# Decoder attention: GpSimd's order of work within a step

### Which function is being tuned?

```python
def _attention(x, wq, wk, wv, wo, cos, sin, causal_bias):   # 16 query heads, 4 key heads, HD = 64, s = 1024, b = 2
    q = (x @ wq).reshape(b, s, NH, HD).transpose(0, 2, 1, 3)
    k = (x @ wk).reshape(b, s, NKV, HD).transpose(0, 2, 1, 3)
    v = (x @ wv).reshape(b, s, NKV, HD).transpose(0, 2, 1, 3)
    q = q * c + _rot_half(q) * sn
    k = k * c + _rot_half(k) * sn
    ...
    scores = jnp.einsum('bhqd,bhkd->bhqk', q, k) / jnp.sqrt(jnp.asarray(HD, x.dtype))
    attn = jax.nn.softmax(scores + causal_bias, axis=-1)
    out = jnp.einsum('bhqk,bhkd->bhqd', attn, v)
    return out.transpose(0, 2, 1, 3).reshape(b, s, NH * HD) @ wo

for l in range(L):
    h = _attention(_rms(x, ln1_w[l]), wq[l], wk[l], wv[l], wo[l], cos, sin, causal_bias)
    x = jnp.clip(x + h, -100.0, 100.0)
    h = _moe(_rms(x, ln2_w[l]), wr[l], wg[l], wu[l], wd[l])        # 8 experts, 2 of them for each token
    x = jnp.clip(x + h, -100.0, 100.0)
```

### What does the change do?

Within a step GpSimd's order was: mask, scaling of a finished pair's heads, rotations, addition. It becomes: mask, rotations, addition, scaling. GpSimd also waits for one more semaphore in front of an expert's weight split in the second half of the layer.

```diff
                 if v >= SPLITS:
+                    pool.wait_ge(m.s_gate, FCH * (v - SPLITS + 1))
                     pool.wait_ge(m.s_up, FCH * (v - SPLITS + 1))
...
                 if s < STEP_COUNT and is_diagonal(s):
                     mask(s)
-                for n in units_at(s):
-                    if MAIN_UNITS[n][0] == "denominators":
-                        store(MAIN_UNITS[n][1])
                 for r in ropes_at(s - SIN_LAG):
                     sines(pool, m, plan, r)
                 if 0 <= s - ADD_LAG < STEP_COUNT and STEPS[s - ADD_LAG][1] > 0:
                     add(s - ADD_LAG)
+                for n in units_at(s):
+                    if MAIN_UNITS[n][0] == "denominators":
+                        store(MAIN_UNITS[n][1])
```

### Where does the old version spend its time?

The page is one execution under the profiler, slowest core; times in us unless marked ns, Lnnn a source line. Parts: engine busy times, 40 slices in busy tenths (PEclk is TensorE's granted clock), DMA queues, the critical chain, the costliest instruction groups (busy, mean ns, idle before and its releaser), DMA issues. The chain is left out here.

```text
span 3301.1 us, 54446 instructions
## 1 busy us (share of the span) xinstructions
PE 2979.9 (90%) x18920; PEld 1713.2 (52%) x18920; DVE 2229.6 (68%) x4574; ACT 1628.2 (49%) x2159; POOL 1590.9 (48%) x1618
## 2 busy tenths in 40 slices
PE   6776775999999999999999989999989999999998
PEld 3213212544555874545547755455468654455587
DVE  7436334788786566796885657968946578878654
ACT  3793792545554325455543345555443354555531
POOL 0000003767766127587663246776642276776611
PEclk9898896999999999999999999999999999999999
DMA  2000002001100112011000110010001200110011
GB/s 59 2 5 8 2 5 75 18 17 30 27 8 14 39 33 62 14 24 30 11 17 25 47 52 18 23 28 18 11 20 49 57 19 17 30 24 11 4 39 45
DMA packets 87086, 85.50 MB, mean 26 GB/s; under 512 B 17824, under 2 KB 64032, under 8 KB 86816
## 3 DMA queue, kind: packets, MB, share of 16 engines
q1 hardware_dynamic: 86816, 82.02, 9.6%
HBM read 36.35 MB, written 2.10 MB: 12 GB/s over the span
## 5 line engine op out<-in xcount | busy, mean ns | idle before, releaser
L1089 ACT ACTIVATE probs<-banks 128x1024 f32<-128x1024 f32 (+1 forms) x512 | 496.1, 969 | 463.1 <-PE banks L1188 409.3
L1009 POOL TENSOR_TENSOR prob_sum<-prob_sum,probs 128x512 f32<-128x512 f32 (+2 forms) x512 | 597.8, 1168 | 16.2 <-POOL prob_sum L1009 15.6
L875 DVE TENSOR_TENSOR prob_sum<-prob_sum,probs 128x512 f32<-128x512 f32 (+2 forms) x512 | 488.0, 953 | 117.2 <-PE banks L1208 39.8
L1208 PE MATMUL banks<-probs,values 128*64 128x512 f32 (+3 forms) x2560 | 496.9, 484 | 0.0
L527 DVE TENSOR_REDUCE earlier<-banks 128x1 f32<-128x512 f32 x512 | 328.7, 683 | 127.9 <-PE banks L721 127.4
L1016 POOL TENSOR_TENSOR mixed<-mixed,recip 128x512 f32<-128x512 f32 x128 | 177.4, 1386 | 387.4 <-ACT recip L625 382.0
L721 PE MATMUL banks<-k_hi,q_hi 64*128 64x512 f32 (+3 forms) x1536 | 288.7, 395 | 48.8 <-issue 16.0
L1178 PE MATMUL banks<-q_hi,k_hi 64*128 64x512 f32 (+2 forms) x1536 | 293.6, 405 | 35.5 <-PEq L400 15.2
L486 POOL TENSOR_TENSOR swapped<-swapped,sin 128x512 f32<-128x512 f32 x160 | 224.5, 1403 | 206.9 <-DMA swapped<-raw 206.9
L919 DVE TENSOR_TENSOR probs<-banks,mixed 128x1024 f32<-128x1024 f32 x128 | 156.7, 1225 | 244.3 <-ACT mixed L1114 115.0
L529 DVE CUSTOM_DVE_ANT_0 unused<-banks,causal 128x128 f32<-128x128 f32 (+3 forms) x512 | 229.8, 485 | 131.6 <-PE banks L721 121.9
(11 more groups left out here) (183 smaller groups left out, 5071.9 us busy)
## 6 DMA issues: line engine op xcount, KB each, us to landing
swapped<-raw SPq DMA_DIRECT2D x640, 64.0 KB, 2.0
wgu<-in_wg_dram SPq DMA_DIRECT2D x64, 128.0 KB, 2.1
wgu<-in_wu_dram SPq DMA_DIRECT2D x64, 128.0 KB, 2.2
wd<-in_wd_dram SPq DMA_DIRECT2D x64, 128.0 KB, 2.3
shift<-maxrow SPq DMA_DIRECT2D x256, 2.0 KB
wq<-in_wq_pairs_dram SPq DMA_DIRECT2D x4, 512.0 KB, 3.6
wo<-in_wo_pairs_dram SPq DMA_DIRECT2D x4, 512.0 KB, 3.6
mixed<-in_x_dram SPq DMA_DIRECT2D x2, 512.0 KB, 5.3
```

The lines of the kernel that those rows point to most:

```text
L875: dve.tensor_tensor(to, to, m.probs[s % PROBS][:, 0, column:column + HALF - q0], ALU.add).then_inc(m.s_add_v, 1)
L1009: pool.tensor_tensor(to, to, m.probs[s % PROBS][:, 1, column:column + HALF - q0], ALU.add).then_inc(m.s_add_p, 1)
L1089: act.activation(to[:, :, q0:HALF], scores[:, :].rearrange("p (k q) -> p k q", k=2)[:, :, q0:HALF], ACT.Exp, scale=1.0 / math.sqrt(HD)).th ...
L1208: mm = pe.matmul(heads[i * HD:(i + 1) * HD, q0:HALF], m.values[k_slot(kh)][:, (kt + x) % 4, g * HD:(g + 1) * HD], probs[:, i, column:colum ...
```

### How fast was the old version?

| | before |
|---|---|
| median of the runs | 3302.78 us |
| profiled execution, own time | 3302.84 us |
| span of its trace | 3301.1 us |
| TensorE matmul busy | 2979.9 us (90%) |
| VectorE busy | 2229.6 us (68%) |
| ScalarE busy | 1628.2 us (49%) |
| GpSimd busy | 1590.9 us (48%) |
| mean granted TensorE clock | 0.969 |

### What was expected?

The prediction took TensorE to set the pace in the decoder's attention; a third of its 18.6 us of waits, 6 to 7 us over four layers, was the gain, giving 3296 us, range 3283 to 3303.5 us.

### Faster or slower?

The kernel needs nearly the same time, 0.28% more.

The kernel became slower: a median of 3311.9 us over 8 runs (3304.55 to 3322.41), where the kernel before took 3302.3 us beside it (8 runs, 3299.18 to 3307.38). The ratio is 1.0028, with a 95% interval of 1.0016 to 1.0039.

The account below looks back on a forecast made before the run.

Parts of the forecast that it names:

- TensorE sets the pace, and what can be won lies in its idle time: Decoder attention, second layer: TensorE matmuls busy 437.31 of 454 us, so any gain lies in about 17 us idle a layer.
- Work is neither added nor removed; only GpSimd's idle time moves: GpSimd in attention: rotations and an addition of 1168 ns fill its 382.0 us idle before scalings; no work changes.
- Masks and rotations come sooner, so ScalarE and VectorE wait less for GpSimd, and TensorE for ScalarE: Attention: shortens ScalarE's 113.4 us wait for rotated queries and VectorE's 39.5 us for masks, thereby TensorE's waits.
- a third was assumed: Share of TensorE's 18.6 us waits for exponentials and denominators' bank taken as GpSimd's lateness: 6 to 7 us over four layers.
- The rest of TensorE's idle time stems from its own issue and VectorE's maxima, which GpSimd doesn't reach: TensorE's remaining idle time in attention was put down to causes outside GpSimd's influence, so no effect was expected there.
- The strongest way to the other side: Output projections wait an addition more in two places a layer, 9 us, giving 3312 us; held unlikely, chance of slower 0.07.
- The added semaphore wait changes nothing: Expert's weight split: up products follow gate products in TensorE's list, so the wait on the former implies the latter.

### Why was the prediction wrong?

The prediction was 3296 us, a gain of 6 to 7 us; measured was a loss of 9.6 us (3311.9 us beside 3302.3, ratio 1.0016 to 1.0039).

**The main cause** is that VectorE and GpSimd block one another when both read operands from SBUF. VectorE's 128x512 cosine product, low part and addition into the running sum, with two SBUF inputs, take 0.68 us at the shortest and up to about 1.8 us when a GpSimd operation started ahead of them. At the places where time was lost, VectorE had run unblocked in GpSimd's idle time in front of a scaling, or had begun ahead of the scaling; the new order filled that idle time and changed who began first. In two stretches of the 160 steps of each layer's attention this pushed back the row maxima that TensorE waits for, and these stretches lost 19.4 us over four layers (steps 20 to 21: 18.5 to 26.7 us; steps 63 to 65: 29.7 to 40.8 us), against gains of 14.3 us at the other steps. Of the 19.4 us, 3.1 are TensorE's lower granted clock, which followed its longer stands in two of the eight cases.

Three experiments show it. With the three VectorE operations replaced by ones with a single SBUF input, the new order was no slower, 3244.39 us against 3245.57 us with the old one, and both stretches had the same length in both orders. That was no matter of VectorE having become faster: with the replacements stretched until VectorE was as busy as in the real kernels (2228.7 and 2231.3 us), the two stretches again had the same length in both orders, though the new order was 3.7 us slower elsewhere (3284.09 against 3280.4 us), a rest that is hardly clear of the spread and stays open. With the old order put back at three steps of each layer alone, both stretches had their old lengths and the kernel took 3301.66 us beside 3305.42 us.

The Trainium skill, "SBUF — State Buffer", section "Who interferes with whom", says that a VectorE instruction with two SBUF inputs contends with a GpSimd instruction that reads SBUF, that one with at most one SBUF input doesn't, outside the modes that take two ports for one input, and that issue order decides who blocks. The traces agree with all three: 0.68 us against up to 1.8, always 0.67 to 0.69 us with one input, and in the third layer a cosine product took 0.69 us where it began 0.6 us ahead of a GpSimd scaling, and 1.77 us where it began 0.57 us behind one.

Point by point:

- *TensorE sets the pace, and what can be won lies in its idle time.* Right, but read one-sidedly. That little can be won doesn't bound what can be lost: VectorE is busy for 368 of 454 us in a layer's stretch, not far behind TensorE's 437, and where it is held up in front of row maxima TensorE can stand for it, as it did for 1.85 us between steps 63 and 65.
- *Work is neither added nor removed; only GpSimd's idle time moves.* This is the step that failed. It took durations as fixed. VectorE was busy for 22 us more with the same instructions (2229.6 to 2251.4 us). In its place the runs showed that durations depend on what GpSimd does beside them. The trace of the kernel before had the sign of it: VectorE's 128x512 additions had a mean of 999 ns where the shortest take 0.68 us.
- *Masks and rotations come sooner, so ScalarE and VectorE wait less for GpSimd, and TensorE for ScalarE.* Right: ScalarE's wait for a rotated query fell from 113.4 to 55.3 us, TensorE's for exponentials from 10.5 to 6.3 and for the denominators' bank from 8.1 to 3.0. The last two fell by 9.3 of their 18.6 us, where a third was assumed. This mechanism was there and was outweighed. What it is worth in time by itself isn't shown: with the blocking taken away the new order came out 1.2 us faster in one pair and 3.7 us slower in the other, and never the 6 to 7 us faster that were forecast.
- *The rest of TensorE's idle time stems from its own issue and VectorE's maxima, which GpSimd doesn't reach.* Wrong: in front of the products that the maxima need, TensorE's wait for the maxima grew from 8.3 to 17.7 us and its idle time put down to issue from 16.0 to 23.8. GpSimd gives VectorE no data for the maxima, but holds up the operations in front of them.
- *The strongest way to the other side: output projections wait for the later scaling, 3312 us.* The number is near the measured one by chance, for the mechanism didn't occur: that wait went from 2.0 to 1.9 us.
- *The added semaphore wait changes nothing.* Not shown either way: without it the new order took 3311.5 us beside 3305.42 for the kernel before, with it 3311.9 us beside 3302.3, ratios of 1.0016 and 1.0028 whose intervals overlap. It isn't the main cause; that it has a share isn't excluded.

Of the traces' difference of 9.5 us, 5.1 lie in the attention. Some 3.6 lie behind the layers' last exponentials, in the expert stages and at the end, where VectorE's squares, with two SBUF inputs too, last 1612 ns instead of 1421 on the mean. In three of the four layers GpSimd's split of an expert's weights now began 0.09 to 0.16 us ahead of one of them and blocked it (2.2 us instead of 1.2), where before the square had begun first, or 0.01 us behind, and had kept its 1.2 us. The kernel without the added wait had this too, and so had the one with the old order at three steps, which lost nothing as a whole. This part was read from traces and wasn't tested by itself.

### What carries over to other kernels?

An idle gap on GpSimd can be what keeps VectorE fast: before filling it, look at which VectorE instructions with two SBUF inputs run in it, and compare their mean duration with that of the shortest ones. A mean well over the minimum at a fixed shape can mean, as it did here, that the duration is in part a wait for the other engine, and a reordering will deal such waits anew. Those that matter stand in front of results that the pacing engine needs: with the order put back at three steps VectorE was still busy for 12.5 us more than in the kernel before, and nothing was lost. Lay the two traces beside one another step by step: a small net change (+5.1 us here) can be a large loss at two places and a gain at many. Trust what repeats in every layer; the sum of one trace moves by several microseconds between executions.

### What did the runs show of the hardware that was not expected?

- The blocking seems to have been dear already in the kernel before: with VectorE's three operations on one SBUF input the old order took 0.9819 of its time, 60 us less. In part that is also shorter VectorE work. With the 128x512 ones stretched to 1.21 us, so that VectorE was as busy as before (2228.7 us; its smaller additions stayed short), it was still 0.9926, some 25 us less.
- It works both ways. GpSimd's scaling, addition and mask are lengthened by VectorE: the scaling's mean was 1458 ns in the new order and 1280 ns where VectorE read one SBUF input; single masks of 128x256 took 0.41 us or about 0.87, and all of them 0.40 to 0.43 in the first pair with one SBUF input.
- A stand of under two microseconds can cost more than itself. Where TensorE stood 1.05 and 0.73 us in step 20, the granted clock fell in one layer and not in the other three, and the stretch took 7.90 us instead of 6.26 to 6.28. Of the eight stretches with such longer stands two had the lower clock in one trace and four in another, with the same attention code. The new order, which has more of these stands, also has the wider spread of times, 3304.55 to 3322.41 us against 3299.18 to 3307.38; that the clock makes the spread isn't shown.
